# Graph attention: ScalarE's copies and exps in turn, transposes five steps behind the scores

### Which function is being tuned?

```python
h = jnp.maximum(_layernorm(x, axis=-1), 0.0)
q = (h @ Wq + bq).reshape(b, n, H, HD)          # k and v in the same way
scores = jnp.einsum('bqhd,bkhd->bhqk', q, k) / jnp.sqrt(jnp.float32(HD))
scores = scores + (1.0 - adj)[None, None, :, :] * -1000000000.0
attn = jax.nn.softmax(scores, axis=-1)
out = jnp.einsum('bhqk,bkhd->bqhd', attn, v).reshape(b, n, d)
x = x + out @ Wo + bo
```

### What was edited?

The loop over the steps of a batch is cut at another place, for all engines. On TensorE an odd step now holds a transpose, the projection and the weighing that are due, the next transpose, and then the scores of two tiles; the transpose is named five steps behind (LAG) and not four, and the steps at which loads, stores, projections and weighings fall are renumbered. On ScalarE each copy of a transpose is followed by one exp, where two copies were followed by two exps. The end of the last batch (`flush`) is written anew for each engine.

```diff
-LAG = 4
+LAG = 5
 QBUFS = 5
...
-    QK_AT = {0: (0, 1), 1: (2,), 2: (3, 4), 4: (5, 6), 5: (7,)}
+    QK_AT = {0: (0, 1), 1: (2,), 2: (3, 4), 3: (5,), 4: (6, 7)}
-    V_AT, Y_AT, X_AT = 3, 6, 7
-    OUT_STEP = 4
+    V_AT, Y_AT, X_AT = 5, 7, 7
+    OUT_STEP = 5
-    OUT_AT = {52: (0, 0), 60: (0, 1), 4: (1, 2), 12: (1, 3), ...
-    WEIGH_AT = {4: (0, 1), 6: (2, 3), 8: (4, 5), 10: (6, 7)}
+    OUT_AT = {53: (0, 0), 61: (0, 1), 5: (1, 2), 13: (1, 3), ...
+    WEIGH_AT = {6: (0, 1), 8: (2, 3), 10: (4, 5), 12: (6, 7)}
     TAKE_BACK, TAKE_AT = divmod(max(WEIGH_AT) + 1 + UT, UT)
...
         def _(pool):
                 for k in range(BT):
-                    if not first or k >= 1:
-                        norm(b, k - 1)
+                    if not first or k >= 2:
+                        norm(b, k - 2)
...
         def _(act):
             def batch(b, first, last):
-                if first:
-                    exp(b, 0)
                 for k in range(1, BT, 2):
                     if k % UT == TAKE_AT and (not first or k >= TAKE_BACK * UT):
                         o_high(b, k // UT - TAKE_BACK)
-                    for j in (k - LAG, k + 1 - LAG):
-                        if not first or j >= 0:
-                            keep_half(b, j)
-                    exp(b, k)
-                    if not (last and k == BT - 1):
-                        exp(b, k + 1)
+                    for j in (k, k + 1):
+                        if not first or j >= LAG:
+                            keep_half(b, j - LAG)
+                        if not first or j >= 2:
+                            exp(b, j - 2)
...
         def _(dve):
                         add_y(b - back, t)
-                    take_low(b, k)
                     if not first or k >= 1:
-                        invert(b, k - 1)
+                        take_low(b, k - 1)
+                    if not first or k >= 2:
+                        invert(b, k - 2)
...
         def _(pe):
                 if first:
                     score(b, 0, first)
-                for k in range(BT):
+                for k in range(1, BT, 2):
                     if not first or k >= LAG:
                         turn(b, k - LAG)
-                    if k % 2 == 1:
-                        score(b, k, first)
-                        if not (last and k == BT - 1):
-                            score(b, k + 1, first)
                     for back, t in outs(k, first):
                         project_out(b - back, t)
-                    for back, step in ((2, k % UT + UT), (1, k % UT)):
-                        if step in WEIGH_AT and (not first or k >= back * UT):
-                            weigh(b, k // UT - back, WEIGH_AT[step])
+                    for back, step in ((2, (k + 1) % UT + UT), (1, (k + 1) % UT)):
+                        if step in WEIGH_AT and (not first or k + 1 >= back * UT):
+                            weigh(b, (k + 1) // UT - back, WEIGH_AT[step])
+                    if not first or k + 1 >= LAG:
+                        turn(b, k + 1 - LAG)
+                    score(b, k, first)
+                    if not (last and k == BT - 1):
+                        score(b, k + 1, first)
```

More of the change, by code:

```diff
@@ L406, in attend_stage @@
     UT = 8
-    QK_AT = {0: (0, 1), 1: (2,), 2: (3, 4), 4: (5, 6), 5: (7,)}
+    QK_AT = {0: (0, 1), 1: (2,), 2: (3, 4), 3: (5,), 4: (6, 7)}
     QK_PARTS = 8
-    V_AT, Y_AT, X_AT = 3, 6, 7
-    OUT_STEP = 4
+    V_AT, Y_AT, X_AT = 5, 7, 7
+    OUT_STEP = 5
     US = 2 * PAIRS
     BT = UT * US
-    OUT_AT = {52: (0, 0), 60: (0, 1), 4: (1, 2), 12: (1, 3), 20: (1, 4), 28: (1, 5), 36: (1, 6), 44: (1, 7)}
-    WEIGH_AT = {4: (0, 1), 6: (2, 3), 8: (4, 5), 10: (6, 7)}
+    OUT_AT = {53: (0, 0), 61: (0, 1), 5: (1, 2), 13: (1, 3), 21: (1, 4), 29: (1, 5), 37: (1, 6), 45: (1, 7)}
+    WEIGH_AT = {6: (0, 1), 8: (2, 3), 10: (4, 5), 12: (6, 7)}
     TAKE_BACK, TAKE_AT = divmod(max(WEIGH_AT) + 1 + UT, UT)
@@ L568, in flush @@
             def flush(b):
+                norm(b, -2)
                 norm(b, -1)
@@ L602, in batch @@
                         o_high(b, k // UT - TAKE_BACK)
-                    for j in (k - LAG, k + 1 - LAG):
-                        if not first or j >= 0:
-                            keep_half(b, j)
-                    exp(b, k)
-                    if not (last and k == BT - 1):
-                        exp(b, k + 1)
+                    for j in (k, k + 1):
[3 more added lines that the diff above has]
+                            exp(b, j - 2)
             def flush(b):
-                o_high(b, -2)
+                exp(b, -1)
                 for k in range(1 - LAG, 0):
+                    if k == -1:
+                        o_high(b, -2)
                     keep_half(b, k)
@@ L659, in batch @@
                         add_y(b - back, t)
-                    take_low(b, k)
                     if not first or k >= 1:
-                        invert(b, k - 1)
+                        take_low(b, k - 1)
+                    if not first or k >= 2:
+                        invert(b, k - 2)
             def flush(b):
+                keep_half(b, -LAG)
+                take_low(b, -1)
+                invert(b, -2)
                 invert(b, -1)
-                for k in range(-LAG, 0):
+                for k in range(1 - LAG, 0):
                     keep_half(b, k)
-                    if k + LAG < 2:
-                        add_y(b - 1, k + LAG + 2)
-                    if k == 1 - LAG:
+                    if k > -3:
+                        add_y(b - 1, k + 4)
+                    if k == -1:
                         o_low(b, -2)
@@ L737, in batch @@
                     score(b, 0, first)
-                for k in range(BT):
+                for k in range(1, BT, 2):
                     if not first or k >= LAG:
                         turn(b, k - LAG)
-                    if k % 2 == 1:
-                        score(b, k, first)
-                        if not (last and k == BT - 1):
-                            score(b, k + 1, first)
                     for back, t in outs(k, first):
                         project_out(b - back, t)
-                    for back, step in ((2, k % UT + UT), (1, k % UT)):
-                        if step in WEIGH_AT and (not first or k >= back * UT):
-                            weigh(b, k // UT - back, WEIGH_AT[step])
+                    for back, step in ((2, (k + 1) % UT + UT), (1, (k + 1) % UT)):
[6 more added lines that the diff above has]
+                        score(b, k + 1, first)
             def flush(b):
-                late = [WEIGH_AT[step] for step in WEIGH_AT if step >= UT]
-                for k in range(-LAG, 0):
+                for k in (1 - LAG, 3 - LAG):
                     turn(b, k)
[L755 to L758, removed]
+                    weigh(b, -2, WEIGH_AT[k + LAG + 9])
+                    turn(b, k + 1)
+                    project_out(b - 1, (k + LAG + 3) // 2)
                 for step in WEIGH_AT:
```

### What did one profiled run look like?

The page is one execution under the profiler, slowest core; times in us unless marked ns, Lnnn a source line. Parts: engine busy times, 40 slices in busy tenths (PEclk is TensorE's granted clock), DMA queues, the critical chain, the costliest instruction groups (busy, mean ns, idle before and its releaser), DMA issues.

```text
span 3972.4 us, 85865 instructions
## 1 busy us (share of the span) xinstructions
PE 3833.1 (96%) x33280; PEld 2566.3 (65%) x33280; DVE 2568.0 (65%) x5117; ACT 2169.6 (55%) x3606; POOL 1311.7 (33%) x1158
## 2 busy tenths in 40 slices
PE   7999999999979999999999999999999999999998
PEld 6888888888855555555555555555555555555555
DVE  5343434444348777777777777777777777777775
ACT  3232322223237666666666666666666666666664
POOL 0000000000014444444444444444444444444443
PEclk9999999999989999999999999999999999999999
DMA  6544435354455555555555555555555555555552
GB/s 217 208 173 182 192 152 213 148 211 169 177 157 143 151 141 147 144 146 147 144 150 141 153 141 148 142 147 147 144 150 141 153 141 150 142 147 146 145 148 84
DMA packets 269662, 617.84 MB, mean 156 GB/s; under 512 B 28416, under 2 KB 28416, under 8 KB 269312
## 3 DMA queue, kind: packets, MB, share of 16 engines
q1 hardware_dynamic: 269312, 613.01, 50.8%
HBM read 411.57 MB, written 201.33 MB: 154 GB/s over the span
## 4 chain that ended last, share of the span: by engine, by line
PE 68%; issue 2%; DVE 0%; DMA 0%; SPq 0%; ACT 0%; DVEq 0%
PE o_ps L719 24%; PE s_ps L690 19%; PE t_ps L704 16%; PE y_ps L731 10%; DMA k_hl<-qk_scratch 0%; DVE pT L637 0%; DVE probs L626 0%; DVE xy L650 0%; SPq L490 0%; SPq L494 0%; ACT probs L580 0%; DVE oT_lo L644 0%; ACT oT_hi L595 0%; ACT pT L586 0%; DVE low L626 0%
## 5 line engine op out<-in xcount | busy, mean ns | idle before, releaser
L554 POOL TENSOR_SCALAR probs<-probs,recip 128x1024 f32<-128x1024 f32 x1024 | 1152.9, 1126 | 2628.0 <-DVE recip L632 2628.0
L626 DVE CUSTOM_DVE_ANT_0 probs<-s_ps,mask 128x1024 f32<-128x1024 f32 x1024 | 1245.7, 1216 | 75.4 <-PE s_ps L690 75.1
L580 ACT ACTIVATE probs<-probs,low 128x1024 f32<-128x1024 f32 x1024 | 1182.6, 1155 | 201.7 <-DVE low L626 187.8
L637 DVE COPY pT<-t_ps 128x512 f32<-128x512 f32 x1024 | 700.4, 684 | 546.1 <-PE t_ps L704 514.2
L704 PEld LDWEIGHTS t_ps<-ident,probs 64*128 64x128 f32 x16384 | 618.6, 139 | 638.9 <-issue 604.9
L586 ACT COPY pT<-t_ps 128x512 f32<-128x512 f32 x1024 | 594.8, 581 | 739.3 <-PE t_ps L704 739.3
L719 PE MATMUL o_ps<-pT,v_sb 128*64 128x512 f32 x4096 | 993.1, 606 | 0.9 <-DVE pT L637 0.9
L704 PE MATMUL t_ps<-ident,probs 64*128 64x64 f32 x16384 | 716.6, 227 | 85.2 <-issue 80.1
L690 PE MATMUL s_ps<-k_hl,q_hh 64*128 64x512 f32 x4096 | 684.6, 412 | 20.1 <-DMA k_hl<-qk_scratch 19.5
L719 PEld LDWEIGHTS o_ps<-pT,v_sb 128*64 128x64 f32 x4096 | 249.6, 136 | 365.7 <-issue 339.7
L297 DVE SCALAR_TENSOR_TENSOR lo_out<-qk_ps,bqk,hi_out 128x1024 fp32r<-128x1024 f32 x128 | 164.3, 1284 | 437.0 <-ACT hi_out L223 437.0
(11 more groups left out here) (58 smaller groups left out, 3866.3 us busy)
## 6 DMA issues: line engine op xcount, KB each, us to landing
k_hl<-qk_scratch SPq DMA_DIRECT2D x512, 256.0 KB, 4.4
qk_scratch<-hi_out SPq DMA_DIRECT2D x128, 512.0 KB, 2.6
qk_scratch<-lo_out SPq DMA_DIRECT2D x128, 512.0 KB, 2.6
q_hh<-qk_scratch SPq DMA_DIRECT2D x256, 256.0 KB, 4.0
q_ll<-qk_scratch SPq DMA_DIRECT2D x256, 256.0 KB, 4.2
v_sb<-v_scratch SPq DMA_DIRECT2D x128, 512.0 KB, 4.0
xs<-in_x SPq DMA_DIRECT2D x16, 2048.0 KB, 9.2
v_scratch<-v_out SPq DMA_DIRECT2D x16, 2048.0 KB, 13.6
```

What stands on the lines that cost most here:

```text
L554: nc.gpsimd.tensor_scalar(probs[:, j, :], probs[:, j, :], recip[:, j:j + 1], 1.0, ALU.mult, ALU.mult).then_inc(normed, 1)
L580: nc.scalar.activation(probs[:, j, :], probs[:, j, :], ACT.Exp, bias=low[:, j:j + 1], scale=-1.0, accum_out=total[:, j:j + 1]).then_inc(ex ...
L626: nc.vector.tensor_tensor_reduce(probs[:, j, :], s_ps[k % 2][:, :], mask[:, qt, :], 1.0, 3.0e38, ALU.add, ALU.min, low[:, j:j + 1]).then_i ...
L637: nc.vector.tensor_copy(pT[:, slot, hd, :, 2 * qt * HD:(2 * qt + 1) * HD], t_ps[0][:, :].rearrange("p (t n) -> p t n", t=T)).then_inc(kept ...
```

### What were the times without the change?

| | us |
|---|---|
| median of 3 runs | 3974.69 |
| the profiled execution: its own time | 3974.17 |
| the profiled execution: its span | 3972.4 |
| TensorE (PE) busy in the span | 3833.1 (96%) |
| VectorE (DVE) busy in the span | 2568.0 (65%) |
| ScalarE (ACT) busy in the span | 2169.6 (55%) |
| GpSimd (POOL) busy in the span | 1311.7 (33%) |
| stretch 2000 to 2400: PE, DVE, ACT, POOL busy of 400 | 389.09, 300.42, 263.59, 187.83 |
| stretch 1300 to 3900: TensorE's waits before the transposes of line 704 | 72.9 in 238 waits, longest 0.7 |

### What did the forecast say?

TensorE was taken to bound the attention stage; removing two waits, 0.38 + 0.56 = 0.94 us a unit over 128 units, saves 120 us, giving 3855 us. The range was 3835 to 3910 us.

### Did it help?

Change in run time: -3.4%.

The changed kernel takes 3839.54 us (median of 4 runs, 3838.70 to 3840.87), beside 3974.55 us before (median of 4, 3974.15 to 3975.63): a ratio of 0.966, 95% interval 0.9643 to 0.9677. That is 135 us less. The forecast was 3855 us.

A forecast was written before the change was run, and what follows sets the result against it.

The forecast's parts named there:

- The place and the cause of the wait: TensorE's transpose after the scores waits for ScalarE's copy, behind an exp late behind VectorE; 1.86 and 2.04 us against 1.48.
- TensorE's order unchanged: In the steady state TensorE keeps transpose, two scores, transpose, weighing; a lag of five gives the same distances.
- The size: Two late transposes in attention, 0.38 + 0.56 = 0.94 us a unit, over 128 units: 120 us on TensorE's path.
- The term that was mis-sized: On TensorE, a transpose that waited also ran some 0.07 us longer to its successor; set against a possible give-back.
- The doubt put in its place: Some gain may come back as VectorE grows tighter, 300 us of 400 busy before; no size given.
- The second wait: The transpose after scores starting 2.04 us after the first score, against 1.48 undisturbed: 0.56 us a unit.
- A projection to hide it: On ScalarE the high half of the output moves behind the second exp, hidden by a projection; no size of its own.
- The other side: Second exp's reciprocal holds VectorE's copies; four transposes waiting 0.4 us lose 1.6 us a unit, 4060 us; slower: chance 0.06.

### Why was the prediction right, and what it mis-sized?

The cause of the gain is ScalarE's order. A unit is eight score tiles, taken in four periods of two; attention has 128 units. In the steady state before, TensorE ran out of work only at the transpose behind two tiles of scores, because the one buffer that it writes into was not yet copied out; ScalarE took that copy up after the exp of the pair's second tile, and at the end of a unit after the high half of the output as well. With ScalarE's new order alone in the kernel before (and VectorE's low half one copy later, to go with it) the time was 3842.75 us, 131 of the 135 us; with ScalarE's old order put back into the kernel after it was 3978.87 us, none of them. The renumbered loop, the lag of five, the new places of the loads and the new end are worth little beside that: 3 to 4 us of gain with ScalarE's new order, 5 us of loss with the old one. They leave TensorE's order in the steady state as it was.

**The place and the cause of the wait.** The forecast said that a transpose waits for a copy that stands behind an exp, late behind VectorE. Right, and shown: with VectorE's addition of the projection cut to a quarter of its columns, the mask operation, the copy and the transpose all started 0.28 to 0.29 us earlier, and the kernel took 3937.22 us. The kernel held five tiles in flight and one transpose buffer before and after; neither was made larger. The Trainium skill says on the page "PSUM — Partial Sum Buffer", section "Engine vs sequencer instructions", that ScalarE's queue is strictly first in, first out. The trace agrees: before, the copy started at 2510.23, right at the end of an exp that ran from 2509.08, though its transpose, from 2508.52, has its modelled end at 2509.23; after, the same copy starts 0.79 us after the start of its transpose, where it had taken 1.71 us.

The page "Perfetto Trace Analysis" of the Trainium skill, section "Optimization Strategy", says that a gap that repeats can mean too few buffers. Here the gap repeated twice a unit, and it went with the same buffers, by the order within one engine. Whether one more transpose buffer would also have removed it, no run here shows.

**TensorE's order unchanged.** Said from the code, and borne out by the rows: transpose, two scores, transpose, weighing on both sides, and a period without a wait took 4.45 us on both sides (2504.07 to 2508.52 before, 2503.10 to 2507.55 after).

**The size.** The forecast summed the late starts of the two waiting transposes, 0.38 + 0.56 = 0.94 us a unit, by 128 units to 120 us, and said 3855 us; measured were 3839.54 us. In the traces 122 units became 129.9 us shorter, 1.06 us each (21.82 to 20.75). The term that was mis-sized is the one that the forecast named and left out: a transpose that had waited took 0.64 to 0.65 us to its successor and not 0.58 to 0.59, twice a unit. That is, to within 0.01 us, the 0.12 us by which 1.06 exceeds 0.94, and 128 x 0.12 is the 15 us that the forecast lacked. The doubt put in its place, that VectorE would give some of it back, did not come true: VectorE went from 300 to 313 us busy of 400, and TensorE's steady state shows no wait for it. That 128 whole units of 1.06 us meet the total is in part chance: 122 units gave 129.9 us, and the other 5.5 us of the span came ahead of these units and behind them, where the forecast summed nothing of its own.

**The second wait.** The forecast gave both waits one cause, the exp ahead of the copy, and no share of its own to the high half. Moving the high half alone behind the copy, with the exps left as they were, gave 3918.74 us, 55 us less, and brought that wait from 2.04 to 1.55 us against 1.48 us undisturbed; so the high half was most of it as the kernel stood. Yet with copies and exps in turn it could stand ahead of the copy at no cost in the steady state (1.47 us). The two are in one queue: whichever is taken out, the other then has room.

**A projection to hide it.** The forecast let the later high half be hidden by a projection. True of the steady state, not of the first batch, whose early units have no projection: there four weighings waited 1.6 us each for the low half, which follows the high half, 6.5 us in all. With the high half put back ahead of the copy, and the low half one copy earlier, these waits were gone and the kernel took 3832.97 us, 6.6 us less than the change itself.

**The other side.** The feared chain, in which the exp that now waits for its copy holds VectorE by its reciprocal and costs up to 0.4 us at each transpose behind scores, did not show up: from 1300 to 3800 us the one wait of TensorE before a transpose is 0.9 us long, at the kernel's end.

### What carries over to other kernels?

In this kernel, on an engine that serves a bottleneck through a single buffer, the operation that frees the buffer must not be late behind work that has slack (here an exp whose tile is transposed 5.2 us after the exp starts, over a period of 4.45 us): 131 us lay in the order of one engine that was busy 55% of the time. A wait that turns up only in some periods can have a local reason, here one more operation on a neighbour: cutting that operation to a quarter took all but 0.09 us of the wait away, and changing the order that handed it on took all of it. What hides a moved operation in the steady state should be looked for in the first round too, where it may be missing.

### What was not expected of the hardware?

The idle time in the trace understates what a wait costs TensorE. Before, the two waits of a unit were recorded as 0.22 and 0.40 us idle, 0.62 us together, and the unit lost 1.06 us. Start to start, the transposes came 0.38 and 0.56 us late: undisturbed, a transpose starts 0.16 us or so before the modelled end of the matmul ahead of it, and that overlap is lost too. And a transpose that had waited took 0.64 to 0.65 us to its successor instead of 0.58 to 0.59. So the 80 us of idle time that the page before sums up for these transposes stood for some 130 us.
